# Reordering the feed-forward tail of a gated cross-attention block

### Which function is being tuned?

```python
x = x + tanh(g_xattn) * attention(layernorm(x), ctx)          # 32 heads, 8 key/value heads, rope, mask
h = layernorm(x)                                              # 2048 tokens x 512
scores = (h @ Wq_w.T) @ keys.T                                # 64 experts
top_vals, top_idx = top_k(scores, 16)
gate = scatter(softmax(top_vals))                             # 2048 x 64
z = (h @ A_w.T).reshape(..., 64, 8) * gate[..., None]         # 512 bottleneck columns
x = x + tanh(g_ffn) * (z @ B_w.T) * 2
```

### What was edited?

In the second and third stages the gates are turned behind the second chunk, not ahead of the first tiles; one expansion moves ahead of these tiles, and another comes between them and the third chunk. The router's products of the second group move ahead of the third chunk of the first group. VectorE takes the statistics of the next group behind the gates. An expansion waits for its chunks one by one. GpSimd splits the last two weight pieces only when the first gates are complete.

```diff
@@ gpsimd, last attention iteration
+                            if ending:
+                                pool.wait_ge(gate_step, GATE_STEPS)
                             piece_part(h, 2)
                             piece_part(h, 3)
@@ vector
-            group_stats(6)
             add_output(1, NIT - 1, 1, 3)
-            moments(6)
             gate_bottleneck(0, 2)
             bottleneck_lo(0, 2)
-            normalise(6, 0)
-            normalise(6, 1)
+            gates_top(1)
             gate_bottleneck(0, 3)
             bottleneck_lo(0, 3)
-            gates_top(1)
             gates_softmax(1)
             for k in range(1, FFN_GROUPS):
+                if more:
+                    group_stats(5 + k)
+                    moments(5 + k)
                 finish(i)
+                if more:
+                    normalise(5 + k, 0)
+                    normalise(5 + k, 1)
                 gate_bottleneck(k, 0)
+                gate_bottleneck(k, 1)
+                bottleneck_lo(k, 0)
+                bottleneck_lo(k, 1)
+                finish(i + 1)
                 if more:
                     token_lo(5 + k, 0)
                     normalise(5 + k, 2)
-                bottleneck_lo(k, 0)
-                if more:
                     token_lo(5 + k, 1)
                     normalise(5 + k, 3)
...
@@ tensor, expand
-                pe.wait_ge(z_lo_ready, (k + 1) * EC)
+                for c in range(EC):
+                    if t == 0:
+                        pe.wait_ge(z_lo_ready, k * EC + c + 1)
...
@@ tensor, order
+            route_group(1)
             bottleneck(0, 2)
-            route_group(1)
+            group_logits(1)
             bottleneck(0, 3)
-            group_logits(1)
             for k in range(1, FFN_GROUPS):
                 more = k + 1 < FFN_GROUPS
                 bottleneck(k, 0)
                 expand(k - 1, 0)
+                bottleneck(k, 1)
                 turn_gates(k)
+                expand(k - 1, 1)
                 if more:
                     turn_tile(5 + k, 0, None)
                     turn_tile(5 + k, 1, None)
-                bottleneck(k, 1)
-                expand(k - 1, 1)
+                expand(k - 1, 2)
+                bottleneck(k, 2)
                 if more:
                     turn_tile(5 + k, 2, None)
                     turn_tile(5 + k, 3, None)
-                bottleneck(k, 2)
-                expand(k - 1, 2)
+                bottleneck(k, 3)
                 if more:
                     route_group(k + 1)
-                bottleneck(k, 3)
+                expand(k - 1, 3)
                 if more:
                     group_logits(k + 1)
-                expand(k - 1, 3)
```

More of the change, by code:

```diff
@@ L841, in _ @@
             turned_hi(5, 3)
-            for m in range(3):
-                bottleneck_hi(0, m)
+            bottleneck_hi(0, 0)
+            bottleneck_hi(0, 1)
             copy_route(1)
+            bottleneck_hi(0, 2)
+            gate_exponential(1)
             bottleneck_hi(0, 3)
-            gate_exponential(1)
             for k in range(1, FFN_GROUPS):
@@ L849, in _ @@
                 copy_gates(k)
+                bottleneck_hi(k, 0)
+                bottleneck_hi(k, 1)
                 if more:
@@ L852, in _ @@
                     turned_hi(5 + k, 1)
-                bottleneck_hi(k, 0)
-                bottleneck_hi(k, 1)
                 if more:
                     turned_hi(5 + k, 2)
-                    turned_hi(5 + k, 3)
                 bottleneck_hi(k, 2)
                 if more:
-                    copy_route(k + 1)
+                    turned_hi(5 + k, 3)
                 bottleneck_hi(k, 3)
                 if more:
+                    copy_route(k + 1)
                     gate_exponential(k + 1)
@@ L1230, in _ @@
                     normalise(5 + k, 2)
-                bottleneck_lo(k, 0)
-                if more:
                     token_lo(5 + k, 1)
                     normalise(5 + k, 3)
-                gate_bottleneck(k, 1)
-                bottleneck_lo(k, 1)
-                finish(i + 1)
+                finish(i + 2)
+                gate_bottleneck(k, 2)
                 if more:
                     token_lo(5 + k, 2)
+                bottleneck_lo(k, 2)
+                if more:
                     token_lo(5 + k, 3)
[L1241 to L1247, removed]
                 gate_bottleneck(k, 3)
                 bottleneck_lo(k, 3)
-                if k == 1:
-                    normalise(7, 0)
-                    normalise(7, 1)
+                finish(i + 3)
                 if more:
                     gates_top(k + 1)
-                finish(i + 3)
-                if more:
                     gates_softmax(k + 1)
@@ L1424, in expand @@
                 tok = slice(t * P, (t + 1) * P)
-                three_products(y_ps[i % 2][:, :], [
-                    (z_hi[k % 2][:, c, tok], z_lo[k % 2][:, c, tok], b_hi[:, c, :], b_lo[:, c, :])
-                    for c in range(EC)]).then_inc(ffn_done, 1)
+                for c in range(EC):
+                    if t == 0:
+                        pe.wait_ge(z_lo_ready, k * EC + c + 1)
+                    done = three_products(y_ps[i % 2][:, :], [
+                        (z_hi[k % 2][:, c, tok], z_lo[k % 2][:, c, tok], b_hi[:, c, :], b_lo[:, c, :])],
+                        begin=c == 0, end=c == EC - 1)
+                done.then_inc(ffn_done, 1)
             def iteration(half, it, first=False, closing=False, m=None):
```

### What did one profiled run look like?

How to read it: one execution, slowest core, us unless ns; L and a number is a source line. 1 busy time by engine, 2 the same in 40 slices (tenths; PEclk the granted TensorE clock), 3 DMA queues, 4 the chain that set the end, 5 groups by cost and what they waited for, 6 DMA issues and landing times.

```text
span 1177.5 us, 22175 instructions
## 1 busy us (share of the span) xinstructions
PE 1156.3 (98%) x7604; PEld 950.5 (81%) x7604; DVE 889.3 (76%) x1694; ACT 438.9 (37%) x692; POOL 468.7 (40%) x278
## 2 busy tenths in 40 slices
PE   5999999999999999999999999999999999999998
PEld 4778888888888888888888888888888888887787
DVE  7878777777777877678778777777777777688763
ACT  4543324343333334355433434233433334532220
POOL 5652435344344425376353424253443434421000
PEclk9999999999999999999999999999999999999999
DMA  9221222222222212232212222222222222110001
GB/s 288 92 95 34 74 57 56 68 59 52 70 55 55 71 38 69 66 93 80 63 40 55 61 49 69 55 74 56 56 55 68 54 70 55 43 40 4 36 36 72
DMA packets 157163, 76.06 MB, mean 65 GB/s; under 512 B 140096, under 2 KB 140224, under 8 KB 156864
## 3 DMA queue, kind: packets, MB, share of 16 engines
q1 hardware_dynamic: 121296, 68.84, 20.8%
q10 hardware_dynamic: 35056, 4.55, 2.3%
q0 software_dynamic: 768, 2.10, 0.5%
HBM read 55.69 MB, written 4.19 MB: 51 GB/s over the span
## 4 chain that ended last, share of the span: by engine, by line
PE 91%; SPq 3%; DVE 2%; DMA 1%; ACT 1%; issue 1%; POOL 1%; ACTq 0%; DVEq 0%
PE proj_ps L1265 16%; PE proj_ps L1267 15%; PE proj_ps L1266 15%; PE y_ps L1265 10%; PE y_ps L1267 10%; PE y_ps L1266 10%; PE soft_ps L1460 6%; PE attn_ps L1541 5%; SPq L392 1%; SPq L361 1%; DMA raw<-ctx_t_dram 1%; PE attn_ps L1281 1%; SPq L387 0%; PE soft_ps L1508 0%; ACT c_hi L647 0%
## 5 line engine op out<-in xcount | busy, mean ns | idle before, releaser
L548 POOL TENSOR_TENSOR swapped<-swapped,sin_t 128x512 f32<-128x512 f32 x160 | 234.8, 1469 | 524.9 <-ACT swapped L688 524.8
L1265 PE MATMUL proj_ps<-x_hi,wq_hi 128*128 128x512 f32 x512 | 207.4, 405 | 0.9 <-issue 0.7
L1265 PE MATMUL y_ps<-wo_hi,o_hi 128*128 128x512 f32 x512 | 200.5, 392 | 1.1 <-DVE o_lo L982 0.7
L1267 PE MATMUL proj_ps<-x_hi,wq_lo 128*128 128x512 f32 x512 | 200.3, 391 | 0.0
L1266 PE MATMUL proj_ps<-x_lo,wq_hi 128*128 128x512 f32 x512 | 199.5, 390 | 0.0
L1267 PE MATMUL y_ps<-wo_hi,o_lo 128*128 128x512 f32 x512 | 199.3, 389 | 0.0
L1266 PE MATMUL y_ps<-wo_lo,o_hi 128*128 128x512 f32 x512 | 199.3, 389 | 0.0
L803 ACT CAST o_hi<-attn_ps 128x512 fp32r<-128x512 f32 x128 | 68.7, 589 | 297.8 <-PE attn_ps L1541 297.8
L974 DVE SCALAR_TENSOR_TENSOR resid<-y_ps,gate_gain,resid 128x512 f32<-128x512 f32 x128 | 95.3, 745 | 73.3 <-PE y_ps L1267 73.3
L687 ACT COPY swapped<-proj_ps 64x512 f32<-64x512 f32 x160 | 93.4, 584 | 139.9 <-PE proj_ps L1267 136.9
L941 DVE TENSOR_TENSOR q_rot<-proj_ps,swapped 128x512 f32<-128x512 f32 x128 | 88.4, 690 | 44.4 <-DVE proj_ps L925 25.0
(11 more groups left out here) (141 smaller groups left out, 1850.2 us busy)
## 6 DMA issues: line engine op xcount, KB each, us to landing
raw<-wo_dram SPq DMA_DIRECT2D x32, 512.0 KB, 3.4
raw<-wq_dram SPq DMA_DIRECT2D x30, 512.0 KB, 3.3
raw<-wkv_dram SPq DMA_DIRECT2D x15, 512.0 KB, 3.3
v_tok<-straight SPq DMA_DIRECT2D x372, 16.0 KB
prob_t<-straight SPq DMA_DIRECT2D x336, 16.0 KB, 1.8
raw<-ctx_t_dram SPq DMA_DIRECT2D x8, 512.0 KB, 6.5
out_dram<-q_rot SPq DMA_DIRECT2D x16, 256.0 KB, 2.0
prob_t<-straight ACTq DMA_DIRECT2D x240, 16.0 KB, 1.9
```

The lines of the kernel that those rows point to most:

```text
L548: nc.gpsimd.tensor_tensor(swapped[:, u % 2, :], swapped[:, u % 2, :], sin_t[:, g * GROUP:(g + 1) * GROUP], ALU.mult).then_inc(sin_done, 1)
L1265: nc.tensor.matmul(ps, l_hi, r_hi, start=begin and i == 0, stop=False)
L1267: done = nc.tensor.matmul(ps, l_lo, r_hi, start=False, stop=end and i == len(parts) - 1)
```

### How long did it take before?

| what | before |
|---|---|
| median time | 1179.37 us |
| profiled execution, own time | 1179.44 us |
| its span | 1177.5 us |
| TensorE busy | 1156.3 us, 98% |
| VectorE busy | 889.3 us, 76% |
| ScalarE busy | 438.9 us, 37% |
| GpSimd busy | 468.7 us, 40% |
| granted TensorE clock | 1.00 |

### What was expected?

TensorE was taken to bound the kernel, able to gain only its two gate waits: 1179.37 - 2.15 (0.88 and 1.27) = 1177.2, plus a tenth for small new stops, 1177.3 us. Range 1176.7 to 1178.5 us.

### What happened to the run time?

About level: a run takes 0.19% less time than it did.

| what | before | after |
|---|---|---|
| median time, 20 executions of each | 1179.26 us | 1176.95 us |
| lowest to highest | 1178.71 to 1179.96 us | 1176.03 to 1178.81 us |
| ratio, 95% interval | 1 | 0.9981 [0.9974, 0.9987] |
| span of the profiled execution | 1177.5 us | 1174.8 us |
| TensorE busy | 1156.3 us | 1156.1 us |

The kernel is 2.31 us faster in the median, and the interval excludes no change.

What follows compares the result with a forecast made beforehand.

Steps and rivals of the forecast that it cites:

- The bound: Whole kernel: TensorE, busy for 98% of the span, can gain only what it loses to two feed-forward waits.
- The size: Both gate turns: each stop costs 0.16 us more than its bracket, 0.88 and 1.27 us, together 2.15 us.
- The tenth of a microsecond allowed for new stops: Added to 1177.2 us for small new stops, giving the forecast 1177.3 us.
- same: Outcome class given chance 0.74, against faster 0.22 and slower 0.04; the gain's ceiling was put just under 0.2%.
- The first stop: First group's gate turn: GpSimd's splitting of weight pieces delays a 2.07 us VectorE step; holding it back saves 0.88 us.
- over 1.5 us: First group's gates: with GpSimd held back they finish this much earlier, ahead of TensorE's need.
- The second stop: Second group's gate turn: 1.27 us of lateness goes, covered by a 2.7 us chunk and an earlier start of the selection.
- The risk: Normalisation behind the gates: first tile ready some 0.5 us early; otherwise tiles 2.5 us late in two stages, 1182.2 us.

### Why was the prediction right?

**The bound.** It was said that TensorE, with 98% of the span, could gain only its two stops in the feed-forward. That held: TensorE was busy for 1156.3 us before and 1156.1 us after, and the trace of the kernel after shows no stop in the feed-forward. This is the main cause of the outcome. TensorE waited twice for gates, with 0.72 and 1.11 us of idle time in the trace, and the change removed both: counted from the last attention scores to the last product, the work took 122.61 us before and 120.43 us after, 2.18 us less, and the kernel went from 1179.26 to 1176.95 us, a ratio of 0.9981 [0.9974, 0.9987].

**The size.** The sum added 0.16 us to each bracket, because a product drawn as 0.39 us long lets the next begin after 0.23 us: 2.15 us in place of 1.83. The measured 2.18 us agrees, but closer than its parts: up to the first turn of the gates 0.83 us were gained against 0.88, behind it 1.35 against 1.27, and the first part differs by 0.2 us between kernels with the same code there. The tenth of a microsecond allowed for new stops was not used; 1177.3 us was forecast and 1176.95 us measured. The forecast gave 0.74 to "same" and took the gain's ceiling as just under 0.2%; the medians differ by 2.31 us (0.196%), and the ratio's interval reaches past 0.2%. On which side of 0.2% the medians fell was luck.

**The first stop.** It was put down to GpSimd, which split two weight pieces while a VectorE step took 2.07 us; both inputs of that step lie in SBUF, the on-chip memory that the engines share. With GpSimd held back until the gates were done, and nothing else changed, that step took 0.42 us, this stop vanished, and the other kept its 1.11 us; with everything but the hold, the step took 2.08 us and a stop of 0.75 us was back. In the kernel before, GpSimd ended at 1067.83 us and the step at 1068.11, so it ran to its end only when GpSimd was through. The two VectorE steps just ahead of it, which read one operand from PSUM, TensorE's accumulators, took 1.29 us together in both kernels, with GpSimd beside them and without. The first gates were complete 17.16 us behind the start of the last attention scores, 18.74 us before: 1.58 us earlier, as the forecast "over 1.5 us" said. The Trainium skill, "SBUF — State Buffer", section "Who interferes with whom", says that a VectorE instruction with two inputs in SBUF contends with a GpSimd instruction that reads SBUF, that one with at most one such input (outside modes that use two ports) does not, and that the port they share is an exclusive lock. By that rule only this step should suffer, and the trace agrees, with 0.41 against 2.07 us.

**The second stop.** It was put down to a turn 1.27 us too early, which a further chunk of 2.7 us would cover, helped by an earlier selection. Both stops went, and in that this was right. But the prediction named only these two parts of the reordering, and the runs show that the outcome hangs on others that it did not price. The turn moves in all three later groups. Moving only the turn (with the hold) left TensorE waiting 0.96 and 0.98 us for the fourth tile of the next groups, since VectorE's work on it stood behind the product with the turned gates; from the first turn to the last product this took 105.23 us against 103.77 without the move. Keeping the new order but turning the gates ahead of the second chunk gave three stops of 0.21, 0.19 and 0.20 us, and from the last attention scores to the last product 1.25 us more than in the kernel after. So the earlier router products and selection did most for the second group: 0.21 us was left of 1.11. The third and fourth groups had had no wait, but before, the third group's gates were complete only 0.06 us ahead of their turn. The new order puts the router's scores behind the last expansion, 2.7 us closer to the old place of the turn, while the selection behind them got faster by 2.37 us only (6.90 against 9.27 us). In these groups the later turn is no gain but what keeps a new stop away.

**The wait by chunk.** The prediction passed over it. With the expansion waiting for all four chunks again, TensorE stopped for 0.84 us at the first expansion, the time from the first turn of the gates to the last product rose by 1.08 us, and the kernel took 1178.36 us. The selection, put ahead of the last chunk's low part on VectorE, makes that part late; only the finer wait hides it.

**The risk.** The normalised tiles were named as what could turn the outcome, the first one 0.5 us ahead of its need. The pair ended at 1095.12 us and TensorE began to turn it at 1095.31 us; at 0.54 us for a single tile the first ended about 1094.66, 0.65 us early. No stop came, but the margin is narrow.

### What carries over to other kernels?

When the bounding engine is busy throughout, list its stops and price each in start times, not by the bracket; the list is about the most that a reordering there can give, and here it gave 2.15 us against 2.18 measured. A moved wait does not go away by itself: the engine that feeds it meets its other work in a new order, so look at what stands behind each instruction that now comes later (here the fourth tile), and let a consumer wait for single parts where the producer's last part has been put back. Before moving a long GpSimd instruction, look for VectorE steps with both inputs in SBUF beside it; delaying the side with 14 us of slack cost nothing.

### What did the runs show that I had not expected?

The start of the program moves more than the whole change. In the profiles the first attention scores began at 29.86, 29.93, 30.00, 30.18, 31.80, 32.20 and 32.90 us, though the code up to there is the same in all; the late ones have a longer first wait of TensorE for normalised tokens (12.86 to 13.21 us against 12.14 to 12.51) and further waits of 0.3 to 1.2 us for normalised tokens and for low parts of the context behind it. What makes these late was not followed. It accounts for the long profiled execution of the kernel that only held GpSimd back: its span is 1.4 us longer than before, its start 2.9 us later, its changed part 1.03 us shorter, and it lacks the late transfer of 0.41 us. That the same scatter moved the executions without a profile is likely, but not shown. Medians of some ten executions could not tell 0.9993 from 1, while the time from the first turn of the gates to the last product repeated to 0.07 us between kernels that share its code (103.81 and 103.77, 102.46 and 102.53 us).
